# New step orders and PSUM places for five engines, and an earlier clearing of the values' tile

## The edit

All five lists are replaced by others with the same steps: 781 on TensorE, with other PSUM places, and likewise on the four other engines. In TensorE's list the first transpose of expert rows, XT.0.0, moves from place 430 to 448, that of the second group, XT.1.0, from 632 to 647, and the transpose of the biases, BT.0.0, from fourth to first. In GpSimd's prologue the mask and the cleared values come ahead of the deviations of batch 0, and a wait for VectorE's normalization is new behind them.

```diff
 TENSOR_ORDER = """
-    T1.0.0@7 QKV.0.1@7 QKV.0.0@6 BT.0.0@5 T1.1.0@7 TK.0.0@6 TQ.0.0@7 QKV.1.0@5 TK.0.1@6 TQ.0.1@4 QKV.1.1@7
-    M.0.6@0 M.0.9@2 M.0.4@4 M.0.1@6 M.0.11@1 T1.2.0@0 M.0.3@2 TK.1.0@0 M.0.7@6 TK.1.1@5 M.0.2@2 M.0.0@4 M.0.13@6
...
-    M.6.6@6 PV.5.3@1 TP.5.2@0 E.6.1@62 E.6.2@4 TP.5.3@1 M.7.11@0 XT.0.0@3 M.7.5@2 TO.5.0@1 HB.0.0@3 XT.0.1@2
...
+    BT.0.0@0 T1.0.0@1 QKV.0.1@2 QKV.0.0@3 T1.1.0@2 TK.0.0@3 QKV.1.1@2 TQ.0.0@1 QKV.1.0@0 TK.0.1@3 TQ.0.1@4
+    T1.2.0@5 M.0.5@4 M.0.4@6 M.0.3@2 M.0.1@0 M.0.6@4 M.0.22@6 M.0.23@0 M.0.17@1 TQ.1.0@4 M.0.11@5 M.0.20@2
...
+    PV.6.1@0 XT.0.0@2 E.6.2@4 TO.5.0@3 HB.0.0@2 TM.6.3@4 M.7.0@6 HB.0.1@3 PJ.5.0@5 M.7.8@0 XT.0.1@2 M.7.2@6
...
             link(pool.memset(half[:], -0.5))
-            pool.wait_ge(var1_ready, 1)
-            inverse_deviations(0).then_inc(rstd_ready, 1)
             link(pool.memset(future[:], 0.0))
             pool.affine_select(out=future[:], in_=future[:], compare_op=ALU.is_ge, fill=NEG, base=0,
                                pattern=[[-1, P]], channel_multiplier=1)
             link(pool.memset(vext[:], 0.0))
             pool.memset(vext[:, :, :, HD:HD + 1], 1.0)
             pool.memset(onesb[:], 1.0)
+            pool.wait_ge(var1_ready, 1)
+            inverse_deviations(0).then_inc(rstd_ready, 1)
+            pool.wait_ge(xn_ready, 1)
             pool.memset(before[:], 0.0)
```

More of the change, by code:

```diff
@@ L73 @@
[L73 to L102, removed]
@@ L133 @@
-    XT.2.6@7 YB.2.11@6 CM.2.8@4 HB.2.12@7 CM.2.9@4 CM.2.10@4 XT.2.7@5 CM.2.11@4 HB.2.13@7 HB.2.14@6 YB.2.12@5
-    YB.2.13@5 YB.2.14@7 CM.2.12@4 CM.2.13@4 CM.2.14@4
+    BT.0.0@0 T1.0.0@1 QKV.0.1@2 QKV.0.0@3 T1.1.0@2 TK.0.0@3 QKV.1.1@2 TQ.0.0@1 QKV.1.0@0 TK.0.1@3 TQ.0.1@4
+    T1.2.0@5 M.0.5@4 M.0.4@6 M.0.3@2 M.0.1@0 M.0.6@4 M.0.22@6 M.0.23@0 M.0.17@1 TQ.1.0@4 M.0.11@5 M.0.20@2
+    QKV.2.1@4 QKV.2.0@0 T1.3.0@1 M.0.19@6 TK.1.0@1 TK.1.1@5 M.0.21@0 M.0.2@4 M.0.0@6 M.0.13@0 M.0.7@2 M.0.14@6
+    M.0.10@0 M.0.8@4 M.0.18@2 M.0.9@4 TK.2.0@0 TQ.1.1@1 M.0.16@2 TM.0.0@0 M.1.5@1 M.0.12@2 M.0.15@4 M.1.11@0
@@ new lines @@
+    E.0.2@6 E.0.0@62 TM.0.1@0 M.1.1@6 M.1.6@4 E.0.1@20 M.1.0@6 E.0.5@0 TM.0.2@4 M.1.4@2 E.0.3@6 PV.0.0@5 E.0.4@2
+    TM.0.3@4 M.1.2@6 TP.0.0@5 TK.2.1@4 M.1.3@0 E.0.8@6 M.1.8@2 TQ.2.0@5 M.1.9@0 M.1.7@6 M.1.10@2 TQ.2.1@5
+    M.1.23@0 PV.0.1@1 E.0.7@46 M.1.17@0 M.1.20@2 TP.0.1@1 E.0.11@6 M.1.13@4 E.0.6@2 M.1.22@6 M.1.14@4 M.1.16@0
+    E.0.10@62 M.1.12@4 M.1.15@6 M.1.19@0 PV.0.2@2 E.0.9@4 TM.1.1@3 TM.1.0@6 TP.0.2@7 M.1.21@2 E.1.2@0 M.1.18@6
+    E.1.1@24 PV.0.3@0 M.2.11@1 M.2.10@6 QKV.3.0@0 M.2.3@4 QKV.3.1@1 T1.4.0@6 M.2.5@7 E.1.0@42 TP.0.3@6 TM.1.2@0
@@ new lines @@
+    M.2.0@4 TO.0.0@1 M.2.6@2 E.1.5@6 PJ.0.0@1 M.2.9@4 E.1.4@26 PV.1.0@1 M.2.7@4 E.1.3@26 TP.1.0@0 TK.3.0@1
+    M.2.8@2 M.2.2@4 E.1.8@6 TK.3.1@0 M.2.1@2 T2.0.0@1 M.2.4@4 TM.1.3@6 RL.0.0@7 H.0.0@1 E.1.7@42 H.0.3@0 H.0.1@7
+    M.2.23@6 PV.1.1@1 RK.0.0@4 H.0.2@5 M.2.17@6 TP.1.1@1 M.2.18@2 TQ.3.0@4 M.2.16@6 E.1.11@0 M.2.22@2 Y.0.0@5
+    M.2.14@6 Y.0.3@5 M.2.21@2 E.1.9@60 Y.0.2@5 M.2.20@2 M.2.13@0 Y.0.1@5 E.1.6@26 TM.2.0@4 M.2.19@0 TQ.3.1@5
+    M.2.15@6 M.2.12@2 E.1.10@40 PV.1.2@6 E.2.0@24 TM.2.1@7 E.2.2@0 TP.1.2@6 PV.1.3@7 E.2.1@4 TM.2.2@6 QKV.4.0@2
@@ new lines @@
+    M.3.11@3 TP.1.3@0 M.3.5@1 QKV.4.1@4 T1.5.0@3 E.2.4@6 PV.2.0@5 M.3.7@2 E.2.8@6 M.3.4@0 E.2.5@4 M.3.2@2
+    M.3.9@6 TO.1.0@0 TP.2.0@1 E.2.3@24 PJ.1.0@0 TM.2.3@2 TK.4.1@3 M.3.10@6 TK.4.0@2 M.3.6@4 PV.2.1@1 M.3.8@6
+    M.3.17@2 E.2.11@4 M.3.3@0 M.3.14@6 TQ.4.0@3 M.3.12@4 M.3.0@0 M.3.23@2 T2.1.0@3 M.3.1@6 TQ.4.1@4 RL.1.0@3
+    M.3.13@0 H.1.1@2 H.1.0@3 H.1.2@6 E.2.7@4 H.1.3@7 TP.2.1@2 M.3.21@6 Y.1.0@3 Y.1.3@3 RK.1.0@4 Y.1.1@3 E.2.10@6
+    M.3.15@4 Y.1.2@3 M.3.22@0 E.2.9@64 M.3.19@2 M.3.16@0 TM.3.1@6 E.2.6@24 TM.3.0@7 PV.2.3@6 M.3.20@0 M.3.18@2
@@ new lines @@
+    PV.2.2@7 E.3.1@4 E.3.2@2 TP.2.2@6 M.4.5@7 M.4.0@4 QKV.5.0@6 TP.2.3@7 E.3.0@20 M.4.11@4 TM.3.2@5 QKV.5.1@7
+    T1.6.0@2 TO.2.0@3 M.4.9@0 M.4.6@4 M.4.7@2 PV.3.0@6 E.3.3@20 PJ.2.0@7 M.4.2@4 M.4.8@2 E.3.5@6 E.3.8@0
+    TP.3.0@4 E.3.4@26 TM.3.3@5 M.4.10@0 TK.5.0@5 M.4.1@6 TK.5.1@4 M.4.4@2 M.4.3@0 TQ.5.0@5 TQ.5.1@6 M.4.17@7
+    M.4.22@2 M.4.23@4 M.4.15@0 M.4.13@6 PV.3.1@5 E.3.11@2 T2.2.0@0 TP.3.1@1 M.4.18@4 E.3.7@26 M.4.12@0 RL.2.0@4
+    M.4.19@6 E.3.6@2 TM.4.0@5 H.2.0@4 E.3.9@6 H.2.1@5 H.2.3@2 M.4.20@6 PV.3.2@3 M.4.21@0 RK.2.0@4 H.2.2@5
@@ new lines @@
+    E.3.10@26 TP.3.2@0 TM.4.1@1 Y.2.0@5 Y.2.2@5 M.4.14@0 Y.2.1@5 E.4.1@26 M.5.3@0 M.5.11@4 Y.2.3@5 M.5.2@2
+    M.5.0@0 M.5.1@6 M.4.16@4 PV.3.3@2 E.4.5@0 M.5.10@4 E.4.2@6 M.5.5@3 TP.3.3@2 M.5.6@0 QKV.6.0@6 E.4.0@24
+    TO.3.0@7 M.5.7@0 QKV.6.1@4 T1.7.0@5 M.5.9@2 E.4.3@6 PV.4.0@5 E.4.4@20 TM.4.2@4 M.5.8@6 TP.4.0@5 PJ.3.0@4
+    E.4.8@2 TK.6.0@5 TK.6.1@0 TM.4.3@1 M.5.4@6 M.5.12@2 PV.4.1@4 E.4.6@60 M.5.17@5 TP.4.1@4 M.5.23@2 TQ.6.0@3
+    E.4.11@6 M.5.18@4 M.5.16@0 T2.3.0@2 TQ.6.1@3 M.5.15@6 RL.3.0@2 E.4.7@4 H.3.1@3 M.5.19@6 H.3.2@2 H.3.0@4
@@ new lines @@
+    TM.5.0@5 H.3.3@0 PV.4.2@1 E.4.9@62 RK.3.0@0 M.5.20@4 TP.4.2@1 Y.3.0@0 M.5.13@4 E.5.2@2 Y.3.2@0 M.5.14@6
+    E.4.10@24 Y.3.3@0 TM.5.1@1 M.5.21@6 M.5.22@2 Y.3.1@0 E.5.1@64 PV.4.3@1 M.6.3@2 M.6.5@0 E.5.5@4 TP.4.3@1
+    M.6.11@2 M.6.7@6 M.6.0@4 E.5.3@20 M.6.1@6 TO.4.0@0 M.6.9@4 M.6.10@2 PJ.4.0@1 E.5.4@46 TM.5.3@0 M.6.4@2
+    QKV.7.1@1 E.5.0@64 TM.5.2@0 QKV.7.0@2 PV.5.1@3 M.6.8@6 M.6.6@4 M.6.19@0 E.5.11@2 TP.5.1@6 M.6.17@7 T2.4.0@4
+    M.6.23@5 M.6.12@2 H.4.0@4 M.6.20@6 RL.4.0@5 H.4.3@2 M.6.22@6 H.4.1@3 M.6.21@4 TQ.7.0@0 M.6.18@6 TK.7.0@1
@@ new lines @@
+    PV.5.0@2 H.4.2@3 RK.4.0@2 TK.7.1@0 M.6.2@6 Y.4.0@1 M.6.13@2 Y.4.3@1 E.5.10@64 TP.5.0@0 Y.4.1@1 M.6.15@2
+    Y.4.2@1 M.6.16@4 E.5.9@62 M.6.14@0 E.5.8@4 TM.6.1@2 CT.0.0@3 TQ.7.1@0 E.5.7@46 PV.5.3@1 E.5.6@46 TM.6.0@0
+    TP.5.3@1 E.6.5@4 E.6.4@62 PV.5.2@0 E.6.3@24 M.7.11@1 TP.5.2@0 M.7.6@6 M.7.5@1 M.7.9@4 M.7.4@2 M.7.1@6
+    PV.6.1@0 XT.0.0@2 E.6.2@4 TO.5.0@3 HB.0.0@2 TM.6.3@4 M.7.0@6 HB.0.1@3 PJ.5.0@5 M.7.8@0 XT.0.1@2 M.7.2@6
+    YB.0.0@4 YB.0.1@4 HB.0.2@5 E.6.11@2 XT.0.2@4 M.7.3@0 M.7.10@6 YB.0.2@4 HB.0.4@5 M.7.7@0 HB.0.3@2 T2.5.0@3
@@ new lines @@
+    XT.0.3@6 HB.0.5@7 YB.0.4@5 YB.0.3@4 H.5.2@6 H.5.3@4 H.5.1@7 H.5.0@6 HB.0.7@4 TP.6.1@7 HB.0.6@6 XT.0.5@7
+    RL.5.0@4 E.6.1@20 YB.0.5@5 XT.0.4@4 YB.0.6@7 HB.0.9@6 E.6.0@24 YB.0.7@7 HB.0.8@0 Y.5.0@1 TM.6.2@2 Y.5.2@1
+    Y.5.1@1 Y.5.3@1 YB.0.8@0 PV.6.0@7 E.6.7@24 XT.0.6@1 YB.0.9@0 M.7.17@1 TP.6.0@6 HB.0.10@7 M.7.14@0 M.7.23@6
+    M.7.19@2 HB.0.11@4 HB.0.12@5 XT.0.7@6 YB.0.10@7 RK.5.0@6 YB.0.11@7 M.7.21@0 HB.0.13@6 XT.0.8@7 HB.0.14@4
+    E.6.6@2 M.7.22@6 YB.0.12@5 YB.0.13@5 M.7.15@6 YB.0.14@4 E.6.8@0 M.7.12@2 HB.0.15@5 HB.0.17@0 M.7.13@6
@@ new lines @@
+    HB.0.16@1 TM.7.0@2 XT.0.9@3 YB.0.15@4 HB.0.18@5 E.6.10@26 PV.6.2@4 YB.0.16@5 M.7.18@0 YB.0.17@5 TP.6.2@4
+    E.6.9@62 TM.7.1@0 HB.0.19@1 XT.0.11@0 E.7.2@4 M.7.20@2 YB.0.18@0 XT.0.10@4 M.7.16@6 HB.0.20@5 HB.0.21@4
+    YB.0.19@0 YB.0.20@1 HB.0.23@0 HB.0.22@5 YB.0.21@1 XT.0.12@0 E.7.0@62 PV.6.3@4 YB.0.22@5 YB.0.23@5 E.7.1@60
+    TM.7.2@4 HB.0.24@2 TP.6.3@3 HB.0.25@0 E.7.5@4 XT.0.13@1 TO.6.0@3 XT.0.14@6 HB.0.26@7 YB.0.24@2 YB.0.25@2
+    PV.7.0@6 E.7.3@20 PJ.6.0@7 E.7.8@4 HB.0.27@6 XT.0.15@7 HB.0.28@0 TP.7.0@1 YB.0.26@7 HB.0.29@1 YB.0.27@7
@@ new lines @@
+    HB.0.30@6 E.7.4@42 XT.0.16@7 YB.0.28@0 HB.0.31@1 T2.6.0@7 XT.0.17@6 YB.0.29@0 TM.7.3@6 YB.0.30@4 RL.6.0@5
+    HB.0.33@0 H.6.2@5 PV.7.1@1 HB.0.32@0 XT.0.18@1 H.6.3@5 YB.0.31@4 H.6.1@7 YB.0.32@0 RK.6.0@6 YB.0.33@0
+    H.6.0@1 HB.0.35@0 HB.0.34@7 XT.0.19@6 E.7.11@2 TP.7.1@1 Y.6.0@0 YB.0.34@1 E.7.6@64 YB.0.35@1 HB.0.36@2
+    HB.0.37@1 XT.0.20@3 CT.1.0@6 Y.6.3@0 Y.6.1@0 YB.0.36@2 HB.0.39@1 YB.0.37@2 HB.0.38@3 HB.0.40@1 E.7.7@64
+    XT.0.21@2 YB.0.38@3 YB.0.39@3 HB.0.41@1 YB.0.40@2 HB.0.42@3 XT.0.22@4 Y.6.2@0 HB.0.43@5 XT.0.23@4 E.7.10@6
@@ new lines @@
+    YB.0.41@2 YB.0.42@3 YB.0.43@3 HB.0.45@2 E.7.9@4 HB.0.44@3 PV.7.2@6 PV.7.3@7 XT.1.0@2 YB.0.44@3 TP.7.3@2
+    TP.7.2@7 YB.0.45@3 TO.7.0@2 HB.0.46@6 PJ.7.0@7 XT.1.1@3 HB.1.1@2 HB.1.0@6 YB.0.46@7 HB.1.2@3 XT.1.2@2
+    YB.1.0@7 YB.1.1@7 HB.1.3@6 HB.1.4@7 XT.1.3@2 YB.1.2@3 T2.7.0@2 YB.1.3@3 RL.7.0@2 H.7.0@3 YB.1.4@2 HB.1.5@6
+    HB.1.6@7 XT.1.4@4 H.7.3@5 H.7.2@3 YB.1.5@2 RK.7.0@6 HB.1.7@3 CT.2.0@2 H.7.1@5 XT.1.5@4 YB.1.6@7 HB.1.9@5
+    HB.1.8@6 XT.1.6@3 YB.1.7@7 Y.7.0@2 Y.7.1@2 YB.1.8@3 HB.1.11@6 Y.7.2@2 YB.1.9@3 HB.1.10@7 RB.7.1@6 RB.7.3@3
@@ new lines @@
+    YB.1.10@7 XT.1.7@3 RB.7.2@6 YB.1.11@7 RB.7.0@3 HB.1.12@6 HB.1.13@3 XT.1.8@7 HB.1.14@4 YB.1.12@5 YB.1.13@5
+    YB.1.14@3 HB.1.15@4 Y.7.3@2 HB.1.16@5 XT.1.9@4 HB.1.17@6 XT.1.10@7 YB.1.15@3 YB.1.16@2 YB.1.17@2 HB.1.19@3
+    HB.1.18@2 XT.1.11@6 YB.1.18@3 YB.1.19@3 HB.1.21@2 HB.1.20@3 YB.1.20@2 XT.2.0@3 YB.1.21@2 HB.2.0@3 HB.1.22@7
+    YB.2.0@6 YB.1.22@3 HB.2.1@2 XT.2.1@7 YB.2.1@6 XT.2.2@7 HB.2.2@3 CM.2.0@2 HB.2.3@6 YB.2.2@3 CM.2.1@2 HB.2.4@7
+    YB.2.3@3 HB.2.5@6 XT.2.3@7 CM.2.3@2 YB.2.4@3 YB.2.5@3 XT.2.4@6 CM.2.2@2 HB.2.7@7 HB.2.6@3 CM.2.4@2 CM.2.5@2
@@ L135 @@
+    XT.2.5@3 YB.2.6@6 YB.2.7@6 HB.2.8@7 HB.2.9@5 HB.2.10@3 XT.2.6@7 YB.2.8@4 CM.2.6@2 CM.2.7@2 YB.2.9@4
```

(15 more changed lines are left out.)

183 lines of the change are left out of this document (84 added, 99 removed).

## The computation

```python
def attn(x, wq, wk, wv, wo, head_dirs, scale):          # x: layernorm of the input
    q3, k3, v = heads(x @ wq), heads(x @ wk), heads(x @ wv)
    scores = einsum('bhtd,bhsd->bhts', q3, k3) * scale + q_on_dir[..., :, None] * k_on_dir[..., None, :]
    attn = softmax(where(causal, scores, -inf))
    return (attn @ v) @ wo
def moe(x, ...):                                        # x: layernorm of input + attention
    shared = gelu(x @ Wfc_s + bfc_s) @ Wproj_s + bproj_s
    topk_p, topk_i = top_k(softmax(x @ Wr), 2)          # weights made to sum to 1, put into gate
    for e in range(8):
        routed += (gelu(x @ Wfc[e] + bfc[e]) @ Wproj[e] + bproj[e]) * gate[:, e:e + 1]
    return shared + routed
x = x + attn(layernorm(x)); x = x + moe(layernorm(x))
```

## Where the time went without the edit

| | |
|---|---|
| median of 3 runs | 597.17 us (597.1 to 599.8) |
| the profiled execution's own time | 598.69 us |
| its span | 596.8 us |
| TensorE (PE) busy | 550.3 us |
| VectorE (DVE) busy | 435.2 us |
| ScalarE (ACT) busy | 389.3 us |
| GpSimd (POOL) busy | 333.8 us |
| TensorE in the chain that ended last | 58% |
| VectorE in it | 15% |

### Its profile

One profiled execution on the slowest core, in us unless ns is written; L12 is line 12 of the kernel. 1 busy time (PEld: TensorE's weight loads), 2 busy tenths in 40 slices (PEclk: granted clock), 3 DMA queues, 4 the chain that ended last, 5 costly groups with the idle time before them and its releaser, 6 DMA issues.

```text
span 596.8 us, 15943 instructions
## 1 busy us (share of the span) xinstructions
PE 550.3 (92%) x5318; PEld 420.7 (70%) x5318; DVE 435.2 (73%) x1147; ACT 389.3 (65%) x687; POOL 333.8 (56%) x434
## 2 busy tenths in 40 slices
...
PEclk9998999999999999999999999999999999999999
...
GB/s 184 48 101 84 264 182 181 2 28 15 75 132 12 170 105 29 149 35 46 19 180 203 222 218 267 263 235 218 244 205 294 247 198 258 253 328 282 279 302 111
DMA packets 62430, 99.49 MB, mean 167 GB/s; under 512 B 9020, under 2 KB 47840, under 8 KB 61920
## 3 DMA queue, kind: packets, MB, share of 16 engines
...
...
## 4 chain that ended last, share of the span: by engine, by line
PE 58%; DVE 15%; issue 7%; DMA 7%; ACT 6%; SPq 3%; POOL 3%; DVEq 0%; POOLq 0%; ACTq 0%
PE banks L1432 10%; PE banks L1519 8%; PE banks L1391 8%; PE banks L1511 7%; PE banks L1342 7%; DVE negmax L1071 6%; PE banks L1489 4%; DMA xblk<-xs 3%; ACT probs L929 3%; PE banks L1393 3%; PE banks L1494 3%; PE banks L1413 2%; DMA ys<-yblk 2%; PE banks L1361 2%; PE banks L1405 1%
## 5 line engine op out<-in xcount | busy, mean ns | idle before, releaser
L1071 DVE TENSOR_REDUCE negmax<-banks 128x2 f32<-128x768 f32 (+3 forms) x192 | 193.2, 1038 | 34.7 <-PE banks L1393 34.2
L929 ACT ACTIVATE probs<-banks 128x1024 f32<-128x1024 f32 x160 | 154.7, 1025 | 29.0 <-PE banks L1413 20.4
L796 POOL TENSOR_SCALAR_AFFINE_SELECT probs<-probs 128x512 f32<-128x512 f32 x128 | 81.9, 640 | 146.1 <-ACT probs L929 140.2
L967 ACT ACTIVATE hblk<-banks,wcur 128x128 f32<-128x128 f32 x340 | 94.8, 383 | 63.4 <-PE banks L1511 60.1
L1391 PE MATMUL banks<-kpad,qst 128*128 128x256 bf16 (+3 forms) x512 | 116.0, 303 | 5.8 <-DVE negmax L1071 2.3
L1393 PE MATMUL banks<-future,identb 128*128 128x128 bf16 x512 | 96.4, 221 | 0.0
L1511 PE MATMUL banks<-xblkT,wcur 128*128 128x128 f32 x680 | 89.7, 278 | 4.4 <-issue 1.4
L1519 PE MATMUL banks<-wcur,hblk 128*128 128x128 f32 x680 | 90.1, 278 | 0.7 <-ACT hblk L967 0.7
L1511 PEld LDWEIGHTS banks<-xblkT,wcur 128*128 128x128 f32 x680 | 81.9, 192 | 9.7 <-issue 3.9
L1519 PEld LDWEIGHTS banks<-wcur,hblk 128*128 128x128 f32 x680 | 82.2, 192 | 4.4 <-issue 3.5
L822 POOL DMA_INDIRECT xs<-x2n,row x64 | 64.0, 1000 | 36.7 <-issue 27.9
...
## 6 DMA issues: line engine op xcount, KB each, us to landing
...
```

The source lines that it names most:

```text
L796: pool.affine_select(out=v, in_=v, compare_op=ALU.is_ge, fill=0.0, base=0, pattern=[[0, R], [1, P]], channel_multiplier=-1).then_inc(maske ...
L929: nc.scalar.activation(probs[:, g % 2, heads[0]:heads[-1] + 1, at:at + P * sum(EUNITS[unit])], src, ACT.Exp).then_inc(exp_done, 1)
L967: ins = nc.scalar.activation(hblk[:, k % 3, q, :], one(PLACE["HB", g, s])[:, P * q:P * q + P], ACT.Gelu_apprx_tanh, bias=wcur[:, k % NW, 2 ...
L1071: dve.tensor_reduce(negmax[:, g, 0, tiles - 1, heads[0]:heads[-1] + 1], unit_view(PLACE["M", b, n], tiles), AX.X, ALU.max, negate=True).th ...
```

## Forecast, written ahead of the run

The prediction took TensorE to bound most of the kernel, busy 550.3 of 596.8 us. Its terms, 597.2 - 0.7 - 3 - 1, gave about 592.5 us, with a range of 583 to 602 us.

## On the chip

Run time went up by 1.3%.

The changed kernel is slower: 606.81 us (median of 4 runs, 604.19 to 607.86) beside 598.29 us for the kernel before in the same comparison, a ratio of 1.0128 with a 95% interval of 1.0096 to 1.016. Its profiled execution took 604.19 us, with a span of 602.4 us, 5.6 us more than the span before.

What follows compares the result with a forecast made beforehand.

Steps and rivals of the forecast that it cites:

- The orders can only win from the 46.5 us in which TensorE stands idle, or lose by adding to them: Whole kernel: TensorE's work stays the same, so new orders only shrink or add to its 46.5 us of idle time.
- Half a microsecond to one from clearing the values earlier: Start: GpSimd's clearing moved into its wait for statistics lets batch 0's normalization run undisturbed, gaining 0.5 to 1 us.
- About 3 us, a fifth of the idle time of the first 50 us: First 50 us: new orders recover a fifth of what is left of TensorE's 18.8 us idle, about 3 us.
- About 1 us from the clock: From 25 to 50 us, where TensorE's clock stands at 0.94: a gain of about 1 us.
- Nothing put on the later stages: Later stages: risk of new waits weighed against small gains, so no gain or loss was counted.
- The named way to a slower kernel: Near the end: first expert transpose 18 steps later, 85 weight loads pressed together, some 8 us more waiting, about 604 us.

## Looking back

### Why the prediction was wrong

The forecast was 592.5 us, faster by about 1%; the kernel became slower, 606.8 us beside 598.3. The main cause is a new wait that the new order of the transfers makes. Clears of the row regions (the DRAM that tokens are sent to by expert) and fills of the weight table (the experts' weights in DRAM) now stand in a dense row ahead of a load of batch 3's keys; one of them held the issuing queue for 5.63 us, TensorE stood 3.36 us for the keys, and its clock then ran at 1.2 GHz until about 161.5 us. With only the clears and fills put back between the key loads, the kernel took 601.0 us in place of 606.8: 5.8 of the 8.5 us. Their traces place the loss: TensorE's list is the same in both, its units start within 0.25 us of each other up to 154 us, and from 165 to 500 us and at the end the changed kernel is about 4 us behind. The 5.8 us are a difference of medians; the clock's share varies between executions. It is 1.7 us in this trace, and (0.30 + 0.38) x 5 = 3.4 us in the trace of a kernel with the same wait and four other units moved.

Point by point:

- **The orders can only win from the 46.5 us in which TensorE stands idle, or lose by adding to them.** This held in part. With the same 5318 matmuls TensorE's idle time grew by 2.5 us, to 49.0, but its busy time grew too, by 3.1 us, from 550.3 to 553.4; why was not examined.
- **Half a microsecond to one from clearing the values earlier.** The mechanism was right; the size came out larger, but not clearly so: with GpSimd's new prologue alone the kernel before took 596.1 us beside 598.6, 2.6 us less (ratio 0.996, 95% interval 0.9931 to 0.9989, or 0.7 to 4.1 us). The normalization fell by 1.42 us, from 2.54 to 1.12, as it no longer ran beside the clearing. The Trainium skill, "SBUF — State Buffer", section "Who interferes with whom", has a rule that fits: a VectorE operation in one of its two-port modes and a GpSimd operation exclude each other, and the later one "fully blocks". The trace agrees: the two of the four instructions that started while the clearing ran took 1.90 and 1.71 us and ended just behind it, at 8.90 and 8.96 us beside 8.82; without it each of the four takes 0.34. Whether more than the 1.42 us reaches the end stays open.
- **About 3 us, a fifth of the idle time of the first 50 us.** This step failed. A fifth of the 18.8 us would be 3.8, and 13.9 of them lie in the first 25 us, where VectorE, named as the limit, is busy for only 16.4 us. From 25 to 65 us TensorE is busy for 30.0 us, before 34.1. VectorE is nearly full in both (37.0 and 38.8 of 40 us), and the new list of TensorE has 26 units of scores for the maxima ahead of the first one for the exponentials, the old one 16, so the first exponentials start at 53.9 us in place of 43.6. The dense transfers of that stretch are not the reason: with them spread, the DMA share fell from 0.85 to 0.23 and TensorE was busy for 29.1 us. The deficit is made up later. As an estimate, every unit of TensorE's list is given its undisturbed time, taken from the traces (some 514 us in all): at 300 us the new lists with the transfers put back have done about 244 us of it, and the old lists with the new prologue the same to within 1.5 us.
- **About 1 us from the clock.** The dip between 45 and 55 us, which gave 0.94, is gone, but another came: 0.81 from 155 to 160 us and 0.85 from 160 to 165, (0.19 + 0.15) x 5 = 1.7 us lost behind the standstill. The mean granted clock is 0.997 in both profiled executions, so this term came to nothing.
- **Nothing put on the later stages.** This is the step that decided: the risk of new waits was weighed against small gains and set to nothing, without a look in the list of the transfers at what must land in time behind what. The key load at 152 us and its wait lie there, and so do the further 4.9 us that the end loses, below.
- **The named way to a slower kernel: a later expert stream pressed against the DMA.** The time came near the 604 us named, but the larger part of the loss, the 5.8 us, came in another way. The stream is later: the first table of expert blocks is ready 25 us later (321.8 us, before 296.7), and the DMA is 0.95 busy from 500 to 540 us, before 0.87. With the weight loads of the last two groups cut to less than half, the kernel before gained 8.3 us and the changed one 4.9, so the distance grew to 11.6 us: lighter weights do not remove the difference. Whether the late stream has a share in the smaller part of the loss is not settled.

The sum of what was shown: the prologue gives 2.6 us, the place of the transfers costs 5.8 us, and the rest of the new lists costs 4.9 us, as the kernel with the transfers put back (601.0 us) stands against the old lists with the same prologue (596.1 us). By the same estimate these two have done equally much of TensorE's work at 540 us, about 467 us; the remaining 46 us then take until TensorE's last matmul 54.8 us with the new lists and 50.5 with the old. So the rest lies in the last 55 us. Three things hold TensorE there. One is the clock: with the new lists it is at 0.85 and 0.81 from 540 to 550 us, behind waits of 0.9 and 1.3 us, which is 1.7 us in this execution; with the old lists it is at 1.00 (TensorE's busy us, clock, DMA share, GB/s, the new lists first):

```profile
540.00:545.00 5.00, 2.90 (x17) 0.85 1.05 347
545.00:550.00 5.00, 4.57 (x33) 0.81 0.95 338
```

```profile
540.00:545.00 5.00, 4.24 (x38) 1.00 0.84 261
545.00:550.00 5.00, 5.00 (x48) 1.00 0.89 273
```

The other two are the weights' transfers and the gelu between a block's two layers. From 540 us on the new lists have 15 loads of a block's weights to issue and the old ones 13, of 578 KB each. In the changed kernel, four units of other work moved between the layers cut the wait for gelu from 3.3 to 1.1 us and left the time the same (606.5 us); taking away weight traffic alone left 4.0 us of waits for gelu. How the 4.9 us divide between the three stays open.

The timed runs of the changed kernel also show how the clock varies: their mean granted clocks are 0.997, 0.994, 0.992 and 0.990, at 604.2, 606.4, 607.9 and 607.2 us. The run with the highest clock is the profiled one and the fastest. The kernel before varies as much (0.988 to 1.000), so this is mostly spread and not the difference.
